# A layer of conditioned linear attention: other chunks, other places for the last outputs, the sums and the key weights

**Profiler page.** How to read it: one execution, slowest core, us unless ns; L and a number is a source line. 1 busy time by engine, 2 the same in 40 slices (tenths; PEclk the granted TensorE clock), 3 DMA queues, 4 the chain that set the end, 5 groups by cost and what they waited for, 6 DMA issues and landing times.

```text
span 559.1 us, 7116 instructions
## 1 busy us (share of the span) xinstructions
PE 486.9 (87%) x2414; PEld 383.8 (69%) x2414; DVE 372.9 (67%) x847; ACT 260.8 (47%) x475; POOL 127.4 (23%) x106
## 2 busy tenths in 40 slices
PE   3889999998999999989989999779999557877666
PEld 1568777866866878878878877557778446666444
DVE  6578868768678288987787667548773756475522
ACT  3424332416564233654645564655651265666460
POOL 0013311212000011332423342440000032444342
PEclk9989999999999999999999999789999978999799
DMA  7981111112232110011321321233200001222232
GB/s 265 324 316 38 39 38 39 38 39 95 76 112 63 50 39 23 17 57 39 113 76 39 114 76 39 75 112 116 76 0 1 0 1 63 89 75 81 70 113 75
DMA packets 23075, 43.48 MB, mean 78 GB/s; under 512 B 1976, under 2 KB 2048, under 8 KB 23040
## 3 DMA queue, kind: packets, MB, share of 16 engines
q1 hardware_dynamic: 21712, 40.41, 21.6%
q10 hardware_dynamic: 1328, 2.62, 1.3%
HBM read 34.64 MB, written 8.39 MB: 77 GB/s over the span
## 4 chain that ended last, share of the span: by engine, by line
PE 64%; DVE 15%; issue 8%; ACT 8%; POOL 3%; DMA 2%; ACTq 0%; POOLq 0%; DVEq 0%
PE ps L902 17%; PE ps L903 16%; PE ps L904 16%; PE ps L907 6%; PE ps L1048 3%; ACT y L322 2%; DVE th L724 2%; DMA y<-in_L_cond_Wk_dram 2%; PE ps L995 1%; POOL res L484 1%; ACT u L334 1%; ACT eqT L245 1%; PE ps L1032 1%; PE ps L949 1%; DVE zT_lo L588 1%
## 5 line engine op out<-in xcount | busy, mean ns | idle before, releaser
L473 POOL TENSOR_TENSOR qs<-qs,qmax 128x512 f32<-128x512 f32 x32 | 36.0, 1124 | 273.1 <-DVE qmax L614 273.1
L334 ACT ACTIVATE u<-ps,ab 128x128 f32<-128x128 f32 x128 | 48.2, 457 | 32.9 <-PE ps L907 27.5
L902 PE MATMUL ps<-wq_hi,zT_hi 128*128 128x512 f32 x128 | 52.6, 411 | 1.9 <-DVE qs L609 1.9
L902 PE MATMUL ps<-wk_hi,zT_hi 128*128 128x512 f32 x128 | 53.2, 416 | 1.0 <-DVE kf L595 1.0
L902 PE MATMUL ps<-ek_hi,zm_hi 128*128 128x512 f32 x128 | 51.1, 399 | 2.2 <-DVE ek_lo L650 1.1
L724 DVE SCALAR_TENSOR_TENSOR th<-th,u 128x512 f32<-128x512 f32 x32 | 24.2, 757 | 42.9 <-ACT th L337 42.9
L903 PE MATMUL ps<-wq_lo,zT_hi 128*128 128x512 f32 x128 | 51.2, 400 | 0.0
L904 PE MATMUL ps<-wq_hi,zT_lo 128*128 128x512 f32 x128 | 51.2, 400 | 0.0
L484 POOL TENSOR_TENSOR res<-res,bo_all 128x512 f32<-128x512 f32 x32 | 44.9, 1404 | 26.7 <-DMA res<-in_x_dram 26.7
L907 PE MATMUL ps<-ident,y 128*128 128x128 f32 x128 | 21.8, 296 | 33.4 <-ACT y L322 33.4
L904 PE MATMUL ps<-wk_hi,zT_lo 128*128 128x512 f32 x128 | 50.6, 395 | 0.0
(11 more groups left out here) (149 smaller groups left out, 1134.2 us busy)
## 6 DMA issues: line engine op xcount, KB each, us to landing
x_in<-in_x_dram SPq DMA_DIRECT2D x31, 512.0 KB, 3.6
res<-in_x_dram SPq DMA_DIRECT2D x32, 256.0 KB, 2.8
out_dram<-res SPq DMA_DIRECT2D x32, 256.0 KB, 2.0
y<-in_L_cond_Wk_dram ACTq DMA_DIRECT2D x1, 1024.0 KB, 8.7
kf<-in_L_cond_Wq_dram ACTq DMA_DIRECT2D x1, 1024.0 KB, 11.8
eq<-in_L_cond_W_out_dram SPq DMA_DIRECT2D x1, 1024.0 KB, 7.6
wv_mod<-in_L_cond_Wv_dram SPq DMA_DIRECT2D x1, 1024.0 KB, 9.8
eq<-in_L_cond_W_emb_dram SPq DMA_DIRECT2D x4, 256.0 KB, 10.4
```

Source lines behind the costliest of these rows:

```text
L334: act.activation(blk(u, f), blk(ps[:, YTB, :], f), ACT.Identity, bias=ab[:, m // T, 1, f:f + 1], scale=ab[:, m // T, 0, f:f + 1]).then_inc ...
L473: pool.tensor_tensor(q_heads, q_heads, qmax[:].unsqueeze(2).broadcast_to([P, H, DH]), ALU.subtract).then_inc(s["q_shift"], 1)
L902: pe.matmul(o, a[0], bb[0], start=start, stop=False)
```

**Timings so far.**

| | before |
|---|---|
| median of 3 runs | 556.83 us (555.85 to 561.12) |
| profiled execution: time, span | 560.96 us, 559.1 us |
| PE, PEld busy | 486.9 us (87%), 383.8 us (69%) |
| DVE, ACT, POOL busy | 372.9 us (67%), 260.8 us (47%), 127.4 us (23%) |
| mean granted clock of TensorE | 0.969 |
| chain that ended last | PE 64%, DVE 15%, issue 8%, ACT 8%, POOL 3%, DMA 2% |

**Reference program.**

```python
xn = _ln(x, ln_w, ln_b)
q = xn @ Wq + bq
k = xn @ Wk + bk + (1.0 - src_mask) * -1000000.0
q = softmax(q.reshape(b, t, h, dh), axis=-1)
k = softmax(k.reshape(b, t, h, dh), axis=1)
v = ((xn @ Wv + bv) * src_mask).reshape(b, t, h, dh)
att = einsum('bnhd,bnhl->bhdl', k, v)
y = einsum('bnhd,bhdl->bnhl', q, att).reshape(b, t, d)
emb_out = (silu(emb) @ W_emb + b_emb)[:, None, :]
scale, shift = split(emb_out, 2, axis=2)
hh = _ln(y, ln2_w, ln2_b) * (1.0 + scale) + shift
return x + silu(hh) @ W_out + b_out
```

**Modification.**

- Statistics of x: the first chunk of four tiles becomes two chunks of two. Those of y: batch 0 ends with two chunks of two, batch 1 goes by 2, 2, 3, 3, 3, 3.
- The last loop: turn_y for tile n of batch 1 comes in step NS[n] (2, 3, 4, 5, then n + 3), product_out two steps later and ahead of that step's turn_y; it has one step less.
- The last outputs of batch 0: the products for tiles 12 and 13 come between the first state steps of batch 1, those for 14 and 15 behind the state steps. From tile 12 on, u and th alternate between two places, the split h lies in zT_hi and zT_lo, and o_bank alternates between two PSUM banks from tile 14 on.
- The sums of the exponentials are taken once, behind the state steps, and not at every fourth of them. `k_less_max` reads the maximum out of PSUM, without the copy to km.
- At the start the vectors of the first layer norm and Wk, in two halves, are loaded first on ScalarE's queue, and the key bias product and the splits of Wk follow the halves. Tiles 2 and 3 of x are loaded behind Wk.
- The masking of tokens (`masked_z`) stays on DVE.

The core of the diff:

```diff
...
-    XC = [[(0, 4), (4, 8), (8, 12), (12, 16)]] * 2
-    YC = [[(0, 4), (4, 8), (8, 12), (12, 16)], [(0, 2), (2, 4), (4, 8), (8, 12), (12, 16)]]
+    XC = [[(0, 2), (2, 4), (4, 8), (8, 12), (12, 16)]] * 2
+    YC = [[(0, 4), (4, 8), (8, 12), (12, 14), (14, 16)], [(0, 2), (2, 4), (4, 7), (7, 10), (10, 13), (13, 16)]]
+
+    NS = [2, 3, 4, 5] + [n + 3 for n in range(4, 16)]
+
+    HT = 12
...
-            return (zm_hi, ek_hi)[m % 2][:, HI - 1, :]
+            return (zm_hi, ek_hi)[m % 2][:, HI - 1, :] if m < HT else zT_hi[:, m % 2].rearrange("p f c -> p (f c)")
 
         def h_lo(m):
-            return (zm_lo, ek_lo)[m % 2][:, LO - 1, :]
+            return (zm_lo, ek_lo)[m % 2][:, LO - 1, :] if m < HT else zT_lo[:, m % 2].rearrange("p f c -> p (f c)")
+
+        def u_of(m):
+            return u[:] if m < HT or m % 2 == 0 else y[:, 4, :] if m < T else kf[:, 0, :]
+
+        def th_of(m):
+            return th[:] if m < HT or m % 2 == 0 else y[:, 5, :] if m < T else kf[:, 1, :]
+
+        def o_bank(m):
+            return ps[:, OB if m < HT or (m > HT + 2 and m % 2) else ZB, :]
...
-            act.dma_start(x_in[:, 2:4, :], x_tok[:, 2:4, :]).then_inc(x_pair[1], 16)
-            for w, raw, done in ((wk, wk_raw, "wk_in"), (wq, wq_raw, "wq_in")):
-                act.dma_start(raw, w.rearrange("(c p) n -> p c n", p=P)).then_inc(s[done], 16)
+            for v, at in ((ln_w, LNW), (ln_b, LNB)):
+                act.dma_start(ln_rows[at:at + NB, :], v.rearrange("(c p) -> c p", p=P)).then_inc(s["ln_in"], 16)
+            for half in range(2):
+                act.dma_start(wk_raw[:, 2 * half:2 * half + 2, :],
+                              wk.rearrange("(c p) n -> p c n", p=P)[:, 2 * half:2 * half + 2, :]).then_inc(s[f"wk_in{half}"], 16)
+            act.dma_start(wq_raw, wq.rearrange("(c p) n -> p c n", p=P)).then_inc(s["wq_in"], 16)
...
-            normalise_y(T - 4)
-            h_high(T - 5)
-            normalise_y(T - 3)
-            scale_shift(T - 4)
-            normalise_y(T - 2)
-            normalise_y(T - 1)
+            h_high(HT - 1)
             zm_high(1, 0)
-            zm_high(1, 1)
-            h_high(T - 4)
-            scale_shift(T - 3)
-            keys_max(1)
-            exp_q(1, T - 2)
-            h_high(T - 3)
-            scale_shift(T - 2)
+            normalise_y(HT + 1)
             exp_k(1, 0)
             ek_high(1, 0)
-            h_high(T - 2)
-            scale_shift(T - 1)
+            scale_shift(HT)
+            zm_high(1, 1)
             exp_k(1, 1)
             ek_high(1, 1)
-            h_high(T - 1)
-            state_steps(1)
+            h_high(HT)
+            scale_shift(HT + 1)
+            exp_q(1, T - 2)
+            normalise_y(HT + 2)
+
+            def last_outputs(n):
+                if n < 3:
+                    h_high(HT + 1 + n)
+                if n < 2:
+                    scale_shift(HT + 2 + n)
+                if n == 0:
+                    normalise_y(HT + 3)
+                if n == 2:
+                    exp_q(1, T - 1)
+
+            state_steps(1, last_outputs)
+            sums_out(1)
 
             turned_q(T)
-            for i in range(T + 6):
-                m = T + i
-                if 0 <= i - 5 < T:
-                    h_high(m - 5)
+            for i in range(NS[-1] + 2):
+                if i - 1 in NS:
+                    scale_shift(T + NS.index(i - 1))
                 if i + 1 < T:
-                    turned_q(m + 1)
-                if i == 1:
-                    exp_q(1, T - 1)
-                if 0 <= i - 4 < T:
-                    normalise_y(m - 4)
-                    scale_shift(m - 4)
+                    turned_q(T + i + 1)
+                if i in NS:
+                    normalise_y(T + NS.index(i))
+                if i - 1 in NS:
+                    h_high(T + NS.index(i - 1))
...
-                dve.wait_ge(s["kmax_ok"], b + 1)
-                dve.tensor_tensor(kf[:, n, :], kf[:, n, :], km[:], ALU.subtract).then_inc(s["k_shift"], 1)
+                dve.wait_ge(s["kmax_ps"], b + 1)
+                dve.tensor_tensor(kf[:, n, :], kf[:, n, :], ps[:, YB + 1, :], ALU.subtract).then_inc(s["k_shift"], 1)
...
+                if t < T - 1:
+                    y_raw(t)
+                    y_finish(t)
+                x_part_end(1, t)
                 if t == 1:
                     condition_scale()
 
-            silu(T - 5)
             keys_top(1)
-            out_tile(T - 6)
+            y_raw(T - 1)
+            masked_z(1, 0)
+            silu(HT - 1)
+            out_tile(HT - 2)
+            k_less_max(1, 0)
+            zm_low(1, 0)
+            k_less_max(1, 1)
+            ek_low(1, 0)
+            masked_z(1, 1)
             q_add(1, T - 2)
             q_top(1, T - 2)
-            masked_z(1, 0)
-            masked_z(1, 1)
-            silu(T - 4)
-            out_tile(T - 5)
-            k_less_max(1, 0)
-            zm_low(1, 0)
-            silu(T - 3)
-            out_tile(T - 4)
-            k_less_max(1, 1)
-            silu(T - 2)
-            out_tile(T - 3)
-            ek_low(1, 0)
-            masked_z(1, 2)
-            k_less_max(1, 2)
-            silu(T - 1)
-            out_tile(T - 2)
-            out_tile(T - 1)
-            state_steps(1)
+            silu(HT)
+            out_tile(HT - 1)
+            y_finish(T - 1)
             q_add(1, T - 1)
             q_top(1, T - 1)
+            k_less_max(1, 2)
+            masked_z(1, 2)
+
+            def last_outputs(n):
+                if n in (1, 2):
+                    out_tile(HT + n - 1)
+                if n < 3:
+                    silu(HT + 1 + n)
+
+            state_steps(1, last_outputs)
             att_blocks(1)
-            for i in range(T + 7):
-                m = T + i
-                if 0 <= i - 5 < T:
-                    silu(m - 5)
-                if 0 <= i - 7 < T:
-                    out_tile(m - 7)
+            out_tile(HT + 2)
+            for i in range(NS[-1] + 4):
+                if i - 3 in NS:
+                    out_tile(T + NS.index(i - 3))
+                if i == 2:
+                    out_tile(HT + 3)
                 if i < T:
-                    y_tile(m)
-                    y_stats(m)
+                    y_tile(T + i)
+                if i - 1 in NS:
+                    silu(T + NS.index(i - 1))
+                if i < T:
+                    y_raw(T + i)
+                    y_finish(T + i)
...
-            def sum_exponentials(b, n):
-
-                pe.wait_ge(s["k_exp"], T * b + n + 1)
-                for k in range(4):
-                    pe.matmul(ps[32 * k:32 * k + 32, YB, :], ones[:], kf[:, n - 3 + k, :], start=(n == 3), stop=(n == T - 1))
+            def sum_exponentials():
+
+                for r in range(0, T, 4):
+                    for k in range(4):
+                        last = pe.matmul(ps[32 * k:32 * k + 32, YB, :], ones[:], kf[:, r + k, :], start=(r == 0), stop=(r == T - 4))
+                last.then_inc(s["den_sum"], 1)
...
-                if n == 2:
-                    pe.wait_ge(s["pick_ok"], 1)
-                    condition_columns()
-                if n == T - 2:
-                    turn_z(1, 0)
+            sum_exponentials()
+            pe.wait_ge(s["pick_ok"], 1)
+            condition_columns()
+            turn_z(1, 0)
+            products_att(0)
+            turn_q(0)
...
+            spread_kmax(1)
+            turn_y(HT)
             product_q(1, T - 2)
-            turn_kmax(1)
-            turn_y(T - 4)
-            spread_kmax(1)
-            product_out(T - 5)
-            turn_y(T - 3)
-            product_out(T - 4)
-            turn_y(T - 2)
-            product_out(T - 3)
-            turn_y(T - 1)
-            product_out(T - 2)
-            product_out(T - 1)
-            for n in range(T):
+            product_out(HT - 1)
+            turn_y(HT + 1)
+            product_q(1, T - 1)
+            product_g(1, 0)
+            product_out(HT)
+            turn_y(HT + 2)
+            product_g(1, 1)
+            product_out(HT + 1)
+            turn_y(HT + 3)
+            for n in range(2, T):
                 product_g(1, n)
-            product_q(1, T - 1)
+            sum_exponentials()
             products_att(1)
             turn_q(T)
-            for i in range(T + 6):
-                m = T + i
+            product_out(HT + 2)
+            for i in range(NS[-1] + 3):
                 if i < T:
-                    product_y(m)
+                    product_y(T + i)
                 if i + 1 < T:
-                    turn_q(m + 1)
-                if 0 <= i - 4 < T:
-                    turn_y(m - 4)
-                if 0 <= i - 6 < T:
-                    product_out(m - 6)
+                    turn_q(T + i + 1)
+                if i == 1:
+                    product_out(HT + 3)
+                if i - 2 in NS:
+                    product_out(T + NS.index(i - 2))
+                if i in NS:
```

(146 more changed lines are left out.)

102 lines of the change are left out of this document (49 added, 53 removed).

**After the run.** New time over old: 0.9319, so faster.

The changed kernel takes 519.13 us (518.61 to 521.1, 4 runs) against 556.48 us; the ratio is 0.9319, interval 0.9263 to 0.9375. That is 37.4 us less, and just under the forecast range. The profiled executions are 560.96 and 521.1 us, each at the upper end of its kernel's runs; their spans are 559.1 and 519.2 us, 39.9 us apart.

What follows compares the result with a forecast made beforehand. TensorE was taken as the bound, its work unchanged. Gains of 3, 6, 5, 12 and 5 us sum to 31 us; less 4 us for new waits, 27 us, giving 530 us, range 520 to 543 us.

Steps and rivals of the forecast that it cites:

- What bounds it: Whole kernel: TensorE, busy 486.9 of 559.1 us with its work unchanged; only idle time and lower-clock time can be given back.
- The last stretch: From 429 us to the end, where batch 1's outputs are made: 5 us, 12 us and 5 us were forecast.
- its start: 429 to 455 us, 10.3 us idle: two held-back output products and the summing of exponentials fill waits, 5 us.
- the loop: Output loop, 455 to 525 us, 18.7 us idle: output product before turn_y hides ScalarE's normalisation, 12 us.
- the drain: 525 to 559 us, 10.9 us idle: alternating u, th and output banks and one step less give 5 us.
- The step length: Output loop: one step falls from 6.18 us, with 1.39 us waiting for normalisation, to near 5.1 us.
- Between the batches: 350 to 378 us, 6.4 us idle at clock 0.82: last four outputs between state products keep TensorE fed, 6 us.
- The start: First 20 us, 11.0 us idle: Wk first, in halves, and statistics over two tokens give 3 us.
- The deduction: 4 us taken off for new waits in moved parts, VectorE's extra short statistics chains and drains that stay serial.
- The way to the other side: Interleaved last outputs stall the second state, loop stays at 6.2 us a step: near 563 us; slower by over 1%, 0.03.

**Why the prediction was right in direction and too small.**

**The main cause.** The kernel went from 556.5 to 519.1 us (ratio 0.9319) because TensorE, which bounds it, has less to wait for while it makes the outputs of batch 1, and between the batches. Of the 39.9 us between the two profiled spans (559.1 and 519.2 us), 24.0 us lie behind the second att products, where idle time fell from 40.0 to 19.9 us. Another 11.3 us lie between the batches: 5.0 us of idle time, and 6.3 us of busy time for the same matmuls, which goes with a granted clock of 1.00 in place of 0.94.

**What bounds it: right.** The forecast took TensorE as the limit, with its amount of work unchanged. Both profiles have 2414 matmul records, and TensorE's busy share rose from 87% to 92%.

**The last stretch: the sum was near, its reason was half the story.** The forecast gave 5 us for its start, 12 us for the loop and 5 us for the drain, 22 us in all; it measured 24.0 us: 16.4 us up to the last product_y and 7.6 us behind it. It explained the loop by one thing: with the output product ahead of turn_y, ScalarE's normalisation hides under the product. (On the chips of the runs told from here on the kernel before took 560.1 to 560.2 us, and each ratio is against that.) Putting turn_y back ahead in the changed kernel did cost what that says: 534.6 us, ratio 0.9551 in place of 0.9319, with TensorE waiting 27.3 us for the normalisation in place of 9.0 us. But the same swap alone, made in the kernel before, took 582.5 us (ratio 1.0411). There the normalisation's wait was nearly gone, and 40.8 us of waiting for the output sum had come. VectorE's list had the silu of a later tile ahead of that sum, the silu needed the turn_y that now stood behind the product, and the single output bank could not be filled again before the sum was read out; a step took 7.16 us. With the lists of VectorE and ScalarE changed as well, the kernel before took 554.9 us (0.9917). Its steps took 5.34 us inside a chunk of statistics, but four steps of a whole chunk took 26.0 us, since the sum stood behind VectorE's chain of statistics while the one bank was full. With a second output bank on top the time was 546.5 us (0.9757), and the four steps took 22.7 us. The changed kernel with single u, th and output bank for batch 1 took 531.0 us (0.9494). So the gain of the loop needs the order on all three engines and the second bank together. The forecast put the alternating places down as a help for the drain only. The three changed lists and the second bank, put into the kernel before, shorten its last stretch from 130.7 to 116.6 us, which is 14.1 of the 24.0 us; about 3.4 us more are the two output products kept for the start of the stretch. The remaining 6.5 us or so (chunks of three, the steps of turn_y, the places of u and th) were not taken apart.

The Trainium skill, "Perfetto Trace Analysis", section "Tensor Engine Instruction (MATMUL, LD_WEIGHTS)", says that ScalarE, VectorE and GpSimd take their work strictly in order. By that rule the swap alone must stall on the sum behind the silu, and the trace agrees: the sum's input was ready before 516 us, and it ran at 519.14 us, right behind the silu of 518.53 us.

**The step length: a little off.** The forecast said about 5.1 us from 6.18 us; it became 5.4 us, the mean of three steps. TensorE still waits 9.0 us for the normalisation and 6.9 us for GpSimd's low part of h in the last stretch.

**Between the batches: the step that failed most.** The forecast gave 6 us, which was the idle time of the stretch from 350 to 378 us (6.4 us). It measured 11.3 us. The forecast named the clock of 0.82 there but did not price it: that term stood at nothing. 28 us at 0.82 are about 5 us less of full clock, an estimate from that one row; in the changed kernel the clock was 1.00 there, and idle time (5.0 us less) and clock (6.3 us less busy time) together give the 11.3 us. How the loss divides is not fixed: two other executions of the same code, of kernels that differ from the kernel before only in the last loop, showed 0.88 and about 8 us of idle time in those 28 us, and the whole stretch took as long. With the last four outputs of batch 0 put back ahead of the state steps, the changed kernel took 529.0 us (0.9464), the clock ahead of the state steps was 0.88, and TensorE waited 5.5 us for the low part of h. By stretch, that gave back 6.4 of the 11.3 us here and 3.4 us at the start of the last loop. The other 4.9 us come from other edits in this stretch, and which of them was not tried.

The Trainium skill, "TensorE: Matmul & The Clock Gate", section "What's actually happening", says that TensorE's clock is gated by how busy it has been, and is either 1.2 or 2.4 GHz. The trace agrees: from 340.7 to 370 us the granted clock was 0.88 with the four outputs ahead of the state steps, where TensorE was busy 23.3 us, and 1.00 in the changed kernel, where it was busy 27.3 us.

**The start: too large.** 3 us were forecast for Wk in halves and statistics over two tokens. 1.4 us lie between the two traces, and that is inside the spread: the first state product came at 127.8 to 130.3 us in four executions with the old start, and at 128.5 to 129.1 us in four with the new one, so no gain is shown. TensorE did start earlier (12.7 us busy in the first 20 us and not 9.0 us), but it now waits 4.3 us for ScalarE's normalised x up to 45 us, a wait that was not there before; 3.8 us of it come at once, at 38.8 us, for tile 4, whose statistics are finished on VectorE only at 37.9 us.

**The loop of batch 1: left out.** It and the first state gave 3.2 us that no term named. TensorE had waited 4.9 us for the normalised y and 1.6 us for the att blocks there. Now it waits 1.4 us for that y, 2.0 us for VectorE's y and 2.9 us, not 1.1 us, for the low part of exp(k). The sums of the exponentials, the att products and the order of the lists moved in this part too; which of them gave the 3.2 us was not tried.

**The deduction: unfounded.** 4 us were taken off for new waits in the moved parts. The new ones (4.3 us at the start, 2.0 us for VectorE's y) lie within stretches that did not become longer. Without the deduction the forecast would have been 526 us; with 11.3 us and not 6 us between the batches, and the 3.2 us, 517 us. The range ended at 520 us, above the 519.1 us measured. That it missed by so little is in part because the start was forecast too large.

**The way to the other side** did not happen: interleaving the last outputs with the state was feared to stall the state. TensorE idled 2.2 us of 66.2 us there. The 563 us given for it were not added up from rows. How much the earlier start of turn_y in the first steps of the last loop is worth by itself was not tried.

**What to carry to other kernels.**

When one engine's order is changed to hide a wait, follow the chain through the lists of the other engines: a swap of the output product and turn_y on TensorE that was worth 13 us in its full setting (spans of 532.6 and 519.2 us) made the kernel 4% slower where VectorE's list and a single PSUM bank had been left as they were. Price a stretch of TensorE by idle time and granted clock together: between the batches 7.2 us were idle, and the changes there gave back 11.3 us. Read a step's length over a whole chunk of statistics, not inside one. Output products of one phase can fill the next: two put among the state steps and two kept for the start of the last loop were worth 9.8 us here (spans of 529.0 and 519.2 us).

**What the runs showed of the hardware.**

VectorE's TENSOR_SCALAR and TENSOR_TENSOR instructions on two to four elements in SBUF take 0.17 us alone. One that starts while a tensor_tensor of GpSimd runs ends with it: it takes up to 1.2 us. In the same trace, batch norm aggregates (0.18 us) and tensor_tensors that read PSUM (0.69 us) are not held up. The timeline of the kernel after, VectorE and GpSimd alone:

```profile
458.05 0.17 DVE L577 TENSOR_SCALAR yst_v<-yst_mv 128x3 f32<-128x3 f32 x1
458.07 1.29 POOL L520 TENSOR_TENSOR zT_lo<-kf,zT_hi 128x512 fp32r<-128x512 f32 x1 [1.55 <-ACT zT_hi L266]
458.26 1.12 DVE L579 TENSOR_SCALAR yst_bits<-yst_v 128x3 uint32<-128x3 uint32 x1
...
459.32 1.28 POOL L524 TENSOR_TENSOR res<-res,bo_all 128x512 f32<-128x512 f32 x1
459.42 1.21 DVE L581 TENSOR_SCALAR yst_y<-yst_bits 128x3 int32<-128x3 uint32 x1
```

GpSimd's instruction ends at 458.07 + 1.29 = 459.36 us and VectorE's at 458.26 + 1.12 = 459.38 us; the next pair ends at 460.60 and 460.63 us. So a chain of statistics is about 2 us longer when it meets both of GpSimd's instructions of a step. The Trainium skill, "Perfetto Trace Analysis", section "Optimizing Scalar/DVE Operations", says that the two engines share a read port to SBUF, and that a VectorE operation which uses both its ports locks it. These rows agree that the two meet there; the one that waits in them is VectorE. What the kernel would gain without the meeting was not tried.
